# Shared expert's first products moved ahead of the experts, two of six rows added on TensorE

## What was changed

Ten pairs of the shared expert's gate and up products (`shared_in`) move from the last stretch to the routing of the last pair and the table's stretch. They use other banks, ScalarE empties both halves (`shared_moved`: silu into gateT in place, a copy of the up half to `sh_up`), and VectorE multiplies the two among the experts' blocks (every eighth block). In the last stretch TensorE does the shared down product and adds rows 5 and 6 of each token's six to the same bank by two products with the identity; VectorE adds the other four, the bank and h. The ring of loaded tiles has six places instead of four. The row loads of the first eight blocks are issued by SyncE instead of ScalarE, block by block between the loads of the weights; ScalarE issues those from block 8 on, as before.

```diff
@@ -61,7 +61,7 @@
-FRING = 4
+FRING = 6
...
@@ -222,8 +224,13 @@
 
         used[0] = 0
         yt = [carve([128, TOPK * D]) for u in range(FRING)]
-        sh_s = [carve([128, 512]) for u in range(2)]
         assert used[0] <= attention_end
+
+
+        used[0] = up_start
+        sh_up = [carve([128, 2, 256]) for i in range(NQ - 1)]
+        sh_up.append(carve([128, 2, REST]))
+        assert used[0] <= up_end
 
         bank = [ctx.enter_context(nc.psum_tensor(f"bank{i}", [128, 512], F32)) for i in range(8)]
...
+
+        def shared_bank(i, s):
+
+            b, c = bank[(2 + s) if i == NQ - 1 else (4 + s) if i % 2 == 0 else s], cols(i)
+            return b[:, 0:2 * c].rearrange("p (m t) -> p m t", m=2)
+
+        def sum_bank(t):
+
+            return bank[(4, 5, 0, 1)[t % 4]]
 
         def job(p, name):
 
...
@@ -381,17 +397,30 @@
                 _, at = nc.values_load_multi_w_load_instructions(
                     tabs[0:1, i, q:q + 2, :].rearrange("p q c -> p (q c)"), engines=[mybir.EngineType.SP], min_val=0, max_val=NE * CAP,
                     skip_runtime_bounds_check_because="the table is clamped to the experts and to the rows of the slots")
+                if b >= 2 and b < RING:
+                    first_rows(b, (at[1], at[3]))
                 for u in range(2):
                     if i > 0:
                         sp.wait_ge(S["y_done"], b + u - LANES + 1)
                     sp.dma_start(moe_w[q + u], a["moe"][bass.ds(at[2 * u] % NE, 1), :, :].rearrange("a p n -> p (a n)"),
                                  cond=(at[2 * u] < NE) if i > 0 else None).then_inc(w_loaded[q + u], 16)
+                return at[1], at[3]
+
+            def first_rows(b, at):
+                for u in range(2):
+                    sp.dma_start(xg[:, b + u, :], x_slots[bass.ds(at[u], 128), :]).then_inc(x_loaded[b + u], 16)
             sp.wait_ge(S["tabs_ready"], 1)
-            for b in range(0, NBLK, 2):
+            at = load_pair(0)
+            sp.wait_ge(S["rows_scattered"], 16 * TOPK * NW)
+            sp.wait_ge(S["zero_rows"], 32)
+            first_rows(0, at)
+            for b in range(2, NBLK, 2):
                 load_pair(b)
 
             for b in range(YRING):
                 sp.wait_ge(y_sent[b], 16 * len(range(b, NBLK, YRING)))
+
+            sp.wait_ge(S["sh_ready"], NQ)
 
             def load_tile(t):
                 n, u = 128 if t < FULL else REST, t % FRING
...
@@ -668,8 +697,20 @@
             deviations(NPAIR - 1)
             x2_turned(0)
             factors_turned(NPAIR - 1)
-            for s_ in range(NQ + 1):
+            def shared_moved(i):
+
+                c = cols(i)
+                act.wait_ge(S["sh_done"], i + 1)
+                g_, u_ = (shared_bank(i, s) for s in range(2))
+                act.activation(gateT[:, :, i * 256:i * 256 + c], g_, ACT.Silu)
+                act.activation(sh_up[i][:, :, :], u_, ACT.Copy).then_inc(S["sh_moved"], 1)
+            for s_ in range(NQ):
                 stages35(s_)
+            shared_moved(0)
+            shared_moved(1)
+            stages35(NQ)
+            for i in range(2, NQ):
+                shared_moved(i)
 
 
             def rows_turned(b):
@@ -695,14 +736,9 @@
                 i, q = divmod(b, LANES)
                 at = nc.values_load(tabs[0:1, i, q, 1:2], engines=[mybir.EngineType.Activation], min_val=0, max_val=NE * CAP,
                                     skip_runtime_bounds_check_because="the table is clamped to the rows of the slots")
-                if b >= RING:
-                    act.wait_ge(S["extras_ready"], (b - RING) // 2 + 1)
+                act.wait_ge(S["extras_ready"], (b - RING) // 2 + 1)
                 act.dma_start(xg[:, b % RING, :], x_slots[bass.ds(at, 128), :]).then_inc(x_loaded[b % RING], 16)
             act.wait_ge(S["tabs_ready"], 1)
-            act.wait_ge(S["rows_scattered"], 16 * TOPK * NW)
-            act.wait_ge(S["zero_rows"], 32)
-            for b in range(RING):
-                load_rows(b)
             rows_turned(0)
             rows_turned(1)
             for b in range(NBLK + 1):
@@ -715,14 +751,6 @@
                 if b >= 1:
                     weighted(b - 1)
 
-
-            def shared_silu(i):
-                act.wait_ge(S["sh_done"], i + 1)
-                if i > 0:
-                    act.wait_ge(S["sh_ready"], i)
-                act.activation(sh_s[0], bank[0][:, :], ACT.Silu).then_inc(S["sh_silu"], 1)
-            for i in range(FULL // 2 + 1):
-                shared_silu(i)
 
 
         @block.tensor
@@ -955,11 +983,27 @@
                     ins = mm(bank[7][0:n, at:at + NE], onesb[:, 0:n], selsum[:, 2 * q + u, :], False, True)
                 ins.then_inc(S["pos_done"], 1)
 
+            def shared_in(i):
+
+                c = cols(i)
+                pe.wait_ge(S["xf_kept"], i + 1)
+                if i >= 2:
+                    pe.wait_ge(S["sh_moved"], i - 1)
+                for s in range(2):
+                    b = shared_bank(i, s)
+                    for m in range(2):
+                        for k in range(2):
+                            ins = mm(b[:, m, :], sgu[:, k, s, m * 128:(m + 1) * 128], gateT[:, k, i * 256:i * 256 + c], k == 0, k == 1)
+                ins.then_inc(S["sh_done"], 1)
+
             def stages35(s):
                 if has(s, 0) and s > 0:
                     mlp_in(s, 0)
                 if has(s, -2):
                     place(s - 2)
+                if s == NQ:
+                    shared_in(0)
+                    shared_in(1)
                 if has(s, 0) and s > 0:
                     mlp_in(s, 1)
                     mlp_in(s, 2)
@@ -971,6 +1015,8 @@
                     mlp_in(s, 3)
                 if has(s, -1):
                     route(s - 1)
+                if s == NQ:
+                    shared_in(2)
                 if has(s, 0):
                     mlp_in(s, 4)
                     mlp_in(s, 5)
@@ -1004,10 +1050,14 @@
 
             pe.wait_ge(S["sel_ready"], NQ)
             mm(bank[6][:, 0:NE], onesb[:, :], selsum[:, NW, :], True, True).then_inc(S["count_done"], 1)
+            shared_in(3)
+            shared_in(4)
             pe.wait_ge(S["tables_bc"], 1)
             for j in range(8):
                 ins = pe.transpose(bank[6 + j // 4][:, j % 4 * 128:j % 4 * 128 + 128], bcs[:, j, :], ident)
             ins.then_inc(S["bc_turned"], 1)
+            for i in range(5, NQ):
+                shared_in(i)
 
 
             def turn_rows(b):
@@ -1037,6 +1087,7 @@
                 mm(bank[6 + b % 2][:, 0:256], sg[b % 2], moe_w[b % LANES][:, 512:768], True, True).then_inc(S["y_done"], 1)
 
             pe.wait_ge(S["own_ready"], 1)
+            pe.wait_ge(S["sh_moved"], NQ)
             turn_rows(0)
             turn_rows(1)
             for b in range(NBLK + 1):
@@ -1049,33 +1100,27 @@
 
 
             pe.wait_ge(S["ys_ready"], NBLK)
-            pe.wait_ge(S["xf_kept"], NQ)
-
-            def shared_in(i, n=256):
-
-                for s in range(2):
-                    if later(i, 1):
-                        pe.wait_ge(S["sh_silu" if s == 0 else "sh_ready"], i)
-                    for m in range(2):
-                        for k in range(2):
-                            ins = mm(bank[s][:, m * 256:m * 256 + n], sgu[:, k, s, m * 128:(m + 1) * 128],
-                                     gateT[:, k, i * 256:i * 256 + n], k == 0, k == 1)
-                ins.then_inc(S["sh_done"], 1)
-
-            def shared_out(i, tiles=((0, 128), (1, 128))):
-                pe.wait_ge(S["sh_ready"], i + 1)
-                for u, n in tiles:
-                    if i > 0:
-                        pe.wait_ge(S["combined"], 2 * i + u - 1)
-                    for k in range(2):
-                        at = k * 256 + u * 128
-                        ins = mm(bank[2 + u][0:n, 0:D], sh_s[1][:, at:at + n], sdw[:, k, :], k == 0, k == 1)
-                    ins.then_inc(S["sd_done"], 1)
-            for i in range(FULL // 2):
-                shared_in(i)
-                shared_out(i)
-            shared_in(FULL // 2, REST)
-            shared_out(FULL // 2, ((0, REST),))
+            pe.wait_ge(S["xgT_ready"], NBLK)
+
+            def shared_out(t, n=128):
+                pe.wait_ge(S["sh_ready"], t // 2 + 1)
+                if t >= 4:
+                    pe.wait_ge(S["sh_added"], t - 3)
+                for k in range(2):
+                    mm(sum_bank(t)[0:n, 0:D], gateT[:, k, t * 128:t * 128 + n], sdw[:, k, :], k == 0, False)
+
+            def rows_added(t, n=128):
+                y_, b = yt[t % FRING], sum_bank(t)
+                pe.wait_ge(y_loaded[t % FRING], 16 * (t // FRING + 1))
+                for r in (TOPK - 2, TOPK - 1):
+                    ins = mm(b[0:n, 0:D], ident[0:n, 0:n], y_[0:n, r * D:(r + 1) * D], False, r == TOPK - 1)
+                ins.then_inc(S["sd_done"], 1)
+            shared_out(0)
+            shared_out(1)
+            for t in range(NW):
```

(44 more changed lines are left out.)

## The program it belongs to

```python
shared = silu(x @ sg_w.T) * (x @ su_w.T) @ sd_w.T          # 256 -> 256 -> 256
topk_w, topk_i = lax.top_k(masked_scores, 6)               # 6 of 64 experts per token
h_e = silu(x @ eg_w[e].T) * (x @ eu_w[e].T)                # 128 wide
routed = sum over the token's 6 experts of weight * (h_e @ ed_w[e].T)
out = h + shared + routed
```

## Baseline

| | before |
|---|---|
| median of 3 runs | 808.12 us (807.57 to 809.65) |
| profiled execution | 808.63 us, span 806.8 us |
| TensorE matmul busy | 723.7 us (90%) |
| VectorE / ScalarE / GpSimd busy | 424.9 / 341.0 / 349.1 us |
| DMA | 119.00 MB, mean 147 GB/s |

### Its profile

How to read it: one execution, slowest core, us unless ns; L and a number is a source line. 1 busy time by engine, 2 the same in 40 slices (tenths; PEclk the granted TensorE clock), 3 DMA queues, 4 the chain that set the end, 5 groups by cost and what they waited for, 6 DMA issues and landing times. The chain is left out here.

```text
span 806.8 us, 16639 instructions
## 1 busy us (share of the span) xinstructions
PE 723.7 (90%) x5214; PEld 633.6 (79%) x5214; DVE 424.9 (53%) x1525; ACT 341.0 (42%) x852; POOL 349.1 (43%) x415
## 2 busy tenths in 40 slices
PE   6997999999989999999941399999999999997775
PEld 4876888888768888888831399999999999996664
DVE  0325566565445677777656144444444444444886
ACT  0001544344434444454420166666666656662000
POOL 1016322121011477777777056666656566662000
PEclk9998999999989999999985599999999999999997
DMA  5889832222100122222223556677766565645883
GB/s 175 259 238 272 225 93 84 88 82 87 45 0 1 41 92 87 90 87 89 92 99 110 175 150 178 215 227 226 227 203 182 163 185 166 177 122 218 282 264 106
DMA packets 77946, 119.00 MB, mean 147 GB/s; under 512 B 13084, under 2 KB 61221, under 8 KB 77862
## 3 DMA queue, kind: packets, MB, share of 16 engines
q1 hardware_dynamic: 32816, 57.05, 23.0%
q10 hardware_dynamic: 31318, 30.68, 14.2%
q0 software_dynamic: 13728, 30.24, 10.5%
HBM read 126.20 MB, written 54.92 MB: 224 GB/s over the span
## 5 line engine op out<-in xcount | busy, mean ns | idle before, releaser
L731 PE MATMUL bank<-W 128*128 128x128 f32 (+13 forms) x4723 | 696.9, 324 | 40.6 <-DVE W L1469 16.5
L731 PEld LDWEIGHTS bank<-W 128*128 128x128 f32 (+8 forms) x4723 | 591.9, 175 | 124.5 <-issue 24.3
L511 POOL DMA_INDIRECT y_tok<-W x174 | 169.1, 972 | 120.2 <-issue 79.4
L488 POOL DMA_INDIRECT x_slots<-W x114 | 114.7, 1006 | 42.8 <-issue 31.8
L1432 DVE TENSOR_TENSOR W<-bank,W 128x128 f32<-128x128 f32 x174 | 50.8, 292 | 145.4 <-ACT W L683 143.4
L691 ACT ACTIVATE W<-bank,W 128x256 f32<-128x256 f32 x174 | 82.6, 475 | 91.4 <-PE bank L731 71.0
L1018 PE MATMUL bank<-W 128*128 128x128 f32 x348 | 67.5, 276 | 15.0 <-DMA W<-x_slots 15.0
L677 ACT ACTIVATE W<-bank 128x256 f32<-128x256 f32 x174 | 66.8, 385 | 32.6 <-issue 32.3
L1018 PEld LDWEIGHTS bank<-W 128*128 128x128 f32 x348 | 44.0, 142 | 15.8 <-issue 15.2
L1152 DVE TENSOR_TENSOR W<-bank,W 111x444 f32<-111x444 f32 x88 | 48.4, 612 | 12.4 <-PE bank L731 12.4
L620 ACT ACTIVATE W<-bank,W 114x256 f32<-114x256 f32 (+3 forms) x60 | 27.4, 458 | 60.3 <-PE bank L731 60.2
(11 more groups left out here) (152 smaller groups left out, 498.8 us busy)
## 6 DMA issues: line engine op xcount, KB each, us to landing
W<-in_moe SPq DMA_DIRECT2D x174, 384.0 KB
W<-x_slots ACTq DMA_DIRECT2D x174, 137.0 KB
W<-y_tok SPq DMA_DIRECT2D x18, 768.0 KB, 5.7
x_slots<-W SPq DMA_DIRECT2D x1, 8768.0 KB, 35.5
W<-in_patches SPq DMA_DIRECT2D x20, 333.0 KB, 6.7
y_tok<-W POOLq DMA_INDIRECT x174
x_rows<-W SPq DMA_DIRECT2D x22, 111.0 KB
h_rows<-W SPq DMA_DIRECT2D x22, 111.0 KB
```

The costliest lines, as they stand in the source:

```text
L488: pool.indirect_dma_start(x_slots, bass.IndirectOffsetOnAxis(ap=slot_i[0:n, t, k:k + 1], axis=0), x[0:n, t, :], None, bounds_check=NE * CA ...
L511: pool.indirect_dma_start(y_tok, bass.IndirectOffsetOnAxis(ap=idx_y[:, b // 2 % EXTRA, b % 2:b % 2 + 1], axis=0), ys[b % YRING], None, bou ...
L731: return pe.matmul(out_, lhsT, rhs, start=start, stop=stop)
```

## On the chip

The edit saved 3.3% of the run time.

| | before | after |
|---|---|---|
| median | 807.85 us (806.87 to 809.65, 4 runs) | 781.3 us (780.21 to 782.13, 4 runs) |
| ratio | 1 | 0.9669, 95% interval 0.9651 to 0.9687 |
| span of the profiled execution | 806.8 us | 779.2 us |
| TensorE / VectorE busy | 723.7 / 424.9 us | 739.4 / 411.6 us |
| DMA moved | 119.00 MB | 119.00 MB |

The kernel is 3.3% faster, by 26.5 us in the medians and 27.6 us in the spans. The prediction was 791 us and its range ended at 784.

A forecast was written before the change was run, and what follows sets the result against it. The prediction took the DMA engines to bound the last stretch at 2.7 us a tile. From 808.1 us it took 14 us there and 3 us net ahead of the experts, giving 791 us, range 784 to 800.

The forecast's parts named there:

- VectorE's pace would end: Last stretch: VectorE, setting 3.43 us a tile, loses the shared product and some adding, so the DMA engines become the limit.
- the rate of the DMA engines: Last stretch: about 340 GB/s for 0.786 MB loaded and 0.131 MB stored a tile, so 2.7 us a tile.
- The last stretch was to save 14 us: Last stretch: 0.73 us saved on each of 19 tiles, 14 us.
- the gain ahead of and in the blocks: Ahead of and in the experts' blocks: a net gain of 3 us.
- 1.8 us a tile for TensorE: Last stretch: four 256-wide products a tile at 0.455 us each, 1.8 us, so TensorE is not the limit.
- 2.0 us for VectorE: Last stretch: VectorE estimated at 2.0 us a tile after the shared product and one add go, so not the limit.
- the forecast first block: Ahead of the experts: shared products end about 454.5 and the first block starts about 3 us earlier than before.
- 1 us lost on the later loads of weights: Experts' blocks: later weights for blocks 2 to 5 may return 1 us of the gain.
- The reason given for that gain: Ahead of the experts: SyncE takes over eight row loads that ScalarE issued for 6.02 us before turning the first block.
- The forecast way to a slower kernel: Gap and end: TensorE at 1.2 GHz, shared products 13 us late, last tiles 4 us in all, 825 us; chance of slower 0.03.

## Review

### Why the prediction was right in its direction and wrong in its size

The main cause of the measured 26.5 us is that the shared expert's gate and up products left the last stretch, which is worth 18.4 us of it. There VectorE set the pace with 3.43 us a tile. It stepped from tile to tile in 2.46 us (746.14, 748.60), and for each pair came its product of the two halves, 0.68 us, and a wait of 1.22 us for TensorE:

```profile
744.23 0.68 DVE L1469 TENSOR_TENSOR W<-bank,W 128x512 f32<-128x512 f32 x1
...
746.14 0.43 DVE L1475 TENSOR_TENSOR W<-bank,W 128x256 f32<-128x256 f32 x1 [1.22 <-PE bank L731]
...
748.60 0.42 DVE L1475 TENSOR_TENSOR W<-bank,W 128x256 f32<-128x256 f32 x1
```

With the move and the other engine's row loads alone (six rows on VectorE, a ring of four), the last stretch took 55.1 us instead of 73.5, and the kernel 785.35 us; with the row loads alone, the last stretch took 74.3 us.

- The prediction said that VectorE's pace would end and the DMA engines would become the limit, and that was right. TensorE's group for a tile now waits for the load from y_tok, the DMA share is 1.02 to 1.04, and with the loads cut from six rows to four, and nothing else taken away, the kernel took 775.75 us and its last stretch 6.9 us less.
- The term that failed is the rate of the DMA engines. The prediction took 340 GB/s, an estimate between 327 and 327/0.92, for 0.917 MB a tile, and so 2.7 us. Full, they moved 413 GB/s (14.44 MB from 735 to 770 us), which makes 0.917/0.413 = 2.2 us, and the timeline shows 2.20. The last stretch was to save 14 us and saved 21.7. With 2.20 us the same sum gives (3.43 - 2.20) x 19 = 23 us, somewhat more than was measured. So 7.7 us of the distance from the forecast 791 to the measured 781.3 lie in this term, and 3.3 in the gain ahead of and in the blocks, forecast at 3 us and measured at 6.3. (These are differences of the profiles and make 11.0 us; the median is 9.7 us below the forecast.)
- Why the estimate was off: the stretch of 20 us that gave 327 GB/s at a share of 0.92 mixes full bursts with weaker slices, and dividing by the share doesn't undo that. The DMA view of the kernel before, from 730 to 807 us in 40 slices of 1.9 us, had the rate in it:

```profile
DMA  1206999998799769879976977894898473011001
GB/s 68 69 1 124 428 431 415 405 410 358 122 365 365 169 226 322 337 109 393 317 186 211 362 308 124 342 381 154 192 396 331 80 203 106 0 68 68 0 0 34
```

While the first tiles were loaded, the engines moved 405 to 431 GB/s; after that VectorE let a new load go only as it finished a tile. Slices that moved 122 and 109 GB/s still show a share of 0.7: the share falls less than the rate. The Trainium skill, page "DMA: Bandwidth & Descriptors", section "Where 436 GB/s comes from", puts the ceiling of the ports into SBUF at 435 GB/s, and the 413 here stand just under it. The same section lets a lower limit of about 358 GB/s bind between HBM and SBUF; this kernel, which runs on one core, moved 413 between the two for 35 us, and the measurement decides.

- The prediction's 1.8 us a tile for TensorE was right and its 2.0 us for VectorE on the safe side: with the shorter loads a tile took 1.80 us, TensorE being busy all the time and VectorE 18.60 of 20 us. Neither mattered to the sum.
- The sum of two rows on TensorE is worth little: without it VectorE takes 2.45 us a tile, 0.25 us above the DMA engines' 2.20, and the last stretch took 55.1 us instead of 51.8. Four places for the tiles instead of six left it at 51.5 us.
- Ahead of the blocks the forecast first block, 3 us earlier, came 3.4 us earlier (457.06 and 460.42 for VectorE's first product), but the net gain by the last block was 6.3 us, not 3. The prediction reckoned with 1 us lost on the later loads of weights, without taking it off in its sum; nothing of it was seen, as TensorE waited for no load between 454 and 728 us. What its sum left out is what TensorE's clock gives back. The engine had 7.6 to 10 us of work in every 10 from 410 to 460 us (0 to 3.5 before) and was at its upper clock when the blocks began (granted clock 1.00, 0.50 before): eight products of the first block took 1.13 us instead of 2.05, and from 460 to 470 us the granted clock was still 0.82 before. Counted from the start of the last scatter into x_slots, VectorE's product came 3.8 us earlier for the first block (12.6 and 16.4 us) and 5.5 us earlier for the third (15.2 and 20.8). So 5.5 of the 6.3 us were there after three blocks; the last 0.8 isn't attributed. Between the same marks four kernels with the same code there as the changed one took 283.0 to 286.8 us, so a difference of 1 us between two profiles says little.
- The reason given for that gain was incomplete. It named ScalarE's 6.02 us of issuing row loads, taken over by SyncE. But the row loads also started at 447.01 instead of 451.43, since only two weight loads shared the DMA engines with the last scattered rows, and no longer six. Holding the later weights back in the kernel before, and nothing else, brought 4.0 us (804.31 us, ratio 0.9944, 0.9917 to 0.9971). SyncE's row loads alone, which do both, brought 7.9 us (800.39 us). The shared products then made the first block 4.0 us later than it could have been, by holding TensorE until 453.97 while the rows had landed by 449.95; 2.0 us of that were left at the last block.
- The forecast way to a slower kernel, TensorE at 1.2 GHz through the gap and the end, didn't come in the changed kernel's profile: its granted clock was 1.00 from 410 to 460 us and from 740 to 770 us, and 0.66 only from 730 to 740, behind the wait for the first tile. A small part of it showed in two others with the same code in the gap (a ring of four; six rows on VectorE): their granted clock was 0.50 from 405 to 415 us, and VectorE's first product came 2.4 us later after the last scatter's start.

### What to carry to other kernels

When a change hands a stretch over to the DMA engines, take their rate from fine slices in which they are full, not from a long stretch at a share below 1: here 405 to 431 GB/s against 327. Work that needs only TensorE and early data is best put where another wait runs anyway, but end it before that wait does; here it overran and made the first block 4 us later. And loads that aren't needed yet, issued ahead of a transfer that everyone waits for, can cost time: holding four of six early weight loads back brought 4 us.

### What the runs showed of the hardware that was not expected

- One core's DMA engines moved 413 GB/s for 35 us, loads of 6 KB a partition and stores of 1 KB a partition together.
- With TensorE doing only four instructions a tile, its granted clock in the last stretch fell to 0.62 (745 to 765 us, six rows on VectorE) and four instructions took 2.05 us; VectorE, busy 19.45 of the 20 us, set the pace.
- The last four to six scatters by GpSimd took 4.5 us (median) to land beside six weight loads of 0.39 MB, and 2.5 to 3.1 us beside two.
- The same code ahead of the blocks met a granted clock of 0.50 or of 1.00 from 405 to 415 us in different profiles, and its shared products ended at 455.00 and 453.97.
- The DMA engines' busy share doesn't tell their rate: it was 0.7 in slices of 122 and 109 GB/s, and 1.02 to 1.03 at 366 as well as at 417.
